# Running two chained products by token half first in a fused four-layer kernel

### What does this kernel compute?

```python
q = _lin_lora(x, _dequant(codes_attn[0], scales_attn[0]), lora_A_h[0], lora_B_attn[0])
k = _lin_lora(x, _dequant(codes_attn[1], scales_attn[1]), lora_A_h[1], lora_B_attn[1])
v = _lin_lora(x, _dequant(codes_attn[2], scales_attn[2]), lora_A_h[2], lora_B_attn[2])
attn = (q + k + v) / 3.0
o = _lin_lora(attn, _dequant(codes_attn[3], scales_attn[3]), lora_A_h[3], lora_B_attn[3])
x1 = x + o
g = _lin_lora(x1, ...)          # 512 -> 1792
u = _lin_lora(x1, ...)          # 512 -> 1792
h = silu(g) * u
d = _lin_lora(h, ...)           # 1792 -> 512
return x1 + d
```

### What does the change do?

The list of (j, hf) pairs is turned to hf first. It orders the ring, the placing of the products, and the counts of the semaphores that VectorE waits on. The wait of the first o product, which was for the last four products of m, all halves, becomes two: the first product of each half waits for the four m products of that half. The first g products do the same with o. The order of g and u stays as it was.

```diff
-        j_hf = [(j, hf) for j in range(KC) for hf in range(HF)]
+        j_hf = [(j, hf) for hf in range(HF) for j in range(KC)]
...
                 for kind, j, hf in taken_at.get(qq, []):
                     key = (kind, j, hf)
                     tokens = slice(512 * hf, 512 * hf + 512)
-                    i = j * HF + hf
+                    i = j * HF + hf if kind == "g" else j_hf.index((j, hf))
                     if kind == "m":
                         dve.wait_ge(S("m_high"), i + 1)
...
                     elif kind == "o":
                         weights_ready(7)
+                        if j == 0:
+                            for k in range(KC):
+                                ring_main.wait_read(pe, ("m", k, hf))
                         if (j, hf) == (0, 0):
-                            for i in range(len(j_hf) - 4, len(j_hf)):
-                                ring_main.wait_read(pe, ("m", *j_hf[i]))
                             pe.wait_ge(S("consts"), 16 * 6)
...
                         weights_ready(N_ATTN + 2 * c + 1)
-                        if (j, hf) == (0, 0):
-                            for i in range(len(j_hf) - 4, len(j_hf)):
-                                ring_main.wait_read(pe, ("o", *j_hf[i]))
+                        if j == 0:
+                            for k in range(KC):
+                                ring_main.wait_read(pe, ("o", k, hf))
```

### Where does the old version spend its time?

How to read it: one execution, slowest core, us unless ns; L and a number is a source line. 1 busy time by engine, 2 the same in 40 slices (tenths; PEclk the granted TensorE clock), 3 DMA queues, 4 the chain that set the end, 5 groups by cost and what they waited for, 6 DMA issues and landing times.

```text
span 873.3 us, 10528 instructions
## 1 busy us (share of the span) xinstructions
PE 753.9 (86%) x4094; PEld 351.5 (40%) x4094; DVE 584.3 (67%) x1014; ACT 418.6 (48%) x573; POOL 6.3 (1%) x18
## 2 busy tenths in 40 slices
PE   0137789999999889999777899999978999999996
PEld 0113334444444345454543434333224444444443
DVE  5899697998964456864676776767758644554334
ACT  4999698999972312221100244554732322222222
POOL 0200000000000000000000000000000000000000
PEclk9857899999999989999878899999989999999999
DMA  9852232423410510315220810000250000000000
GB/s 297 234 154 83 72 92 78 121 84 97 121 49 0 193 51 4 108 15 116 33 26 23 163 62 3 2 2 1 98 193 1 1 13 13 12 4 10 13 13 24
DMA packets 24576, 58.47 MB, mean 67 GB/s; under 512 B 4416, under 2 KB 11904, under 8 KB 22128
## 3 DMA queue, kind: packets, MB, share of 16 engines
q1 hardware_dynamic: 23952, 54.78, 22.8%
q0 software_dynamic: 576, 3.03, 1.4%
HBM read 52.26 MB, written 5.54 MB: 66 GB/s over the span
## 4 chain that ended last, share of the span: by engine, by line
PE 73%; DVE 14%; ACT 6%; DMA 3%; issue 3%; SPq 1%; DVEq 0%; ACTq 0%
PE psum L1248 44%; PE psum L1425 7%; PE psum L1388 4%; ACT arena L629 4%; PE psum L1507 3%; PE psum L1352 3%; DVE arena L1067 3%; DVE arena L861 3%; PE psum L1492 2%; PE psum L1239 2%; DMA arena<-in_lora 2%; ACT arena L615 2%; PE psum L1409 2%; PE psum L1389 1%; PE psum L1467 1%
## 5 line engine op out<-in xcount | busy, mean ns | idle before, releaser
L1248 PE MATMUL psum<-arena 128*128 128x512 f16 (+3 forms) x2096 | 416.4, 358 | 20.2 <-DVE arena L861 14.2
L1248 PEld LDWEIGHTS psum<-arena 128*128 128x128 f16 x2096 | 191.3, 99 | 242.5 <-issue 21.1
L629 ACT ACTIVATE arena<-arena 128x1024 f32<-128x1024 f32 x174 | 169.9, 1050 | 6.8 <-DVE arena L879 6.7
L1067 DVE TENSOR_REDUCE arena<-psum 128x1 f32<-128x512 f32 (+3 forms) x176 | 108.4, 638 | 48.2 <-PE psum L1389 46.4
L782 ACT ACTIVATE arena<-psum 128x1024 f32<-128x1024 f32 x80 | 80.4, 1022 | 67.0 <-PE psum L1494 34.2
L1223 DVE TENSOR_TENSOR arena<-arena 128x512 f32<-128x512 f32 x56 | 38.7, 691 | 86.4 <-ACT arena L810 86.1
L615 ACT ACTIVATE arena<-psum 128x512 f16<-128x512 f32 (+1 forms) x74 | 39.3, 559 | 116.3 <-PE psum L1352 53.4
L810 ACT ACTIVATE arena<-psum,arena 128x512 f32<-128x512 f32 x64 | 43.6, 685 | 93.1 <-PE psum L1248 90.3
L1388 PE MATMUL psum<-arena 80*128 80x128 f16 (+3 forms) x256 | 73.4, 326 | 10.0 <-DVE arena L1067 7.9
L861 DVE SCALAR_TENSOR_TENSOR arena<-psum,arena 128x512 f16<-128x512 f32 (+1 forms) x74 | 45.7, 642 | 53.8 <-ACT arena L615 53.8
L615 ACT ACTIVATE arena<-arena 128x512 f16<-128x512 f32 (+5 forms) x65 | 56.0, 897 | 35.1 <-DVE arena L995 17.2
(11 more groups left out here) (96 smaller groups left out, 632.5 us busy)
## 6 DMA issues: line engine op xcount, KB each, us to landing
arena<-in_w_e SPq DMA_DIRECT2D x8, 1024.0 KB, 4.9
arena<-in_codes_gu SPq DMA_DIRECT2D x14, 512.0 KB, 6.9
arena<-in_codes_attn SPq DMA_DIRECT2D x8, 512.0 KB, 11.5
arena<-in_x SPq DMA_DIRECT2D x4, 1024.0 KB, 8.4
arena<-q_half SPq DMA_DIRECT2D x32, 128.0 KB, 4.4
arena<-in_scales_gu SPq DMA_DIRECT2D x14, 256.0 KB
arena<-in_codes_down SPq DMA_DIRECT2D x7, 512.0 KB, 6.8
arena<-in_scales_down SPq DMA_DIRECT2D x14, 256.0 KB
```

The lines of the kernel that those rows point to most:

```text
L629: nc.scalar.activation(WB[n % 8], WB[n % 8], ACT.Prelu, bias=bias, scale=scale, alpha=slope).then_inc(S("line"), 1)
L1067: V.tensor_reduce(MX[:, tt, h:h + g], ring_max.at(key)[:, 0:g * w].rearrange("p (g w) -> p g w", g=g), AX_X, ALU.max).then_inc(ring_max.fr ...
L1248: ins = mm(dst, l, r, start=(i == 0), stop=(i == len(pairs) - 1))
```

### How fast was the old version?

| | |
|---|---|
| time, median of 3 runs | 875.75 us (874.63 to 877.47) |
| the profiled execution | 875.49 us, span 873.3 us |
| mean granted TensorE clock | 0.947 |
| TensorE matmul busy | 753.9 us, 86% |
| VectorE busy | 584.3 us, 67% |
| ScalarE busy | 418.6 us, 48% |
| products and other matmuls of L1248 | 2096, 416.4 us |

### What did the forecast say?

TensorE was taken to set the pace, stopped twice: 5.07 + 3.40 us idle plus 2.9 + 1.7 us of lower clock make 13.1 us. Less 1 us for short stops, 875.75 - 12.1 = 863.6 us, range 860.5 to 868.5.

### What happened to the run time?

Faster: a run takes 1.6% less time than it did.

The changed kernel takes 861.24 us (861.1 to 862.25), against 876.36 us (874.63 to 877.47) for the kernel before in the same session: ratio 0.9839, 95% interval 0.982 to 0.9858. That is faster: by about 14 us by the ratio, while the two medians lie 15.1 us apart. The profiled execution took 861.33 us, with a span of 859.1 us.

The account below looks back on a forecast made before the run.

Parts of the forecast that it names:

- two stops: TensorE idle 5.07 us ahead of the first o product and 3.40 us ahead of the first g product, both removed.
- price of 13.1 us: TensorE's gain from m into g without a stop: 5.07 + 3.40 idle plus 2.9 + 1.7 at the lower clock.
- the 1 us taken off for ScalarE: Among g and u: 1 us deducted for short stops, as four PSUM banks should take up most of TensorE's lead.
- the clock's part of the price: Matmuls at the lower clock behind the stops: 2.9 us lost ahead of 84 others, 1.7 us in the 72 from 132.01.
- a serial tail: TensorE stands still ahead of o and g until ScalarE and VectorE split the last product, not for lack of work.
- ScalarE could move forward by 10.6 us at most: ScalarE waits for TensorE 9.9 and 3.1 us in this stretch; about 2.4 us inside m stays.
- TensorE would run some 2.5 us further ahead of it: From 150 to 240 us ScalarE is as full as TensorE, so TensorE's lead over it grows by some 2.5 us.
- The rival: TensorE stops for a bank twice among g and u, 16 us against the 12.1 gained, about 880 us; slower overall: 0.02.

### Why was the prediction right?

The forecast was 863.6 us, in a range of 860.5 to 868.5; measured were 861.24 us against 876.36, and in a second session 862.18 against 875.65. The forecast had TensorE run from m through o into g without its two stops, and take the idle time and the slow matmuls behind them out of the launch. That held, and its price of 13.1 us came within 0.2 us in the stage, from the middle of m to the end of g and u. One term, the 1 us taken off for ScalarE, was wrong, and the clock's part of the price was near in part by luck, as said below.

**The main cause.** The first o product reads only half 0 of m, and the first g product only half 0 of o, but in the kernel before each waited until ScalarE and VectorE had split the last block of half 1 as well (written its high and its low float16 part). TensorE stood still for 5.07 us ahead of o and for 3.40 us ahead of g. Both stops are gone: from 71 to 136 us TensorE has no gap. With the waits for all blocks put back and only the new order kept, both stops came back (5.07 and 3.41 us), and the kernel took 875.51 us, ratio 1.0009. With only the second stop put back it took 868.81 us, ratio 0.9916, and the stage became 6.5 us longer than in the changed kernel.

**What the stops consisted of.** The prediction called them a serial tail. The rows of the kernel before show that splitting the last block was the smaller part (start us, us, what):

```profile
93.35 2.94 ACT L629 ACTIVATE arena<-arena 128x1024 f32<-128x1024 f32 x3
96.19 1.99 ACT L615 ACTIVATE arena<-arena 128x1024 f16<-128x1024 f32 x2
98.08 0.58 ACT L615 ACTIVATE arena<-psum 128x512 f16<-128x512 f32 x1
98.70 0.69 DVE L861 SCALAR_TENSOR_TENSOR arena<-psum,arena 128x512 f16<-128x512 f32 x1 [1.53 <-ACT arena L615]
```

TensorE ended m at 94.69 us, but ScalarE, in its program order, first decoded weights of later products, until 98.08 us: 3.4 us of the stop. The high and the low part of the last block took the 1.3 us behind that. Ahead of g it was VectorE, which decoded until 131.08 us, after ScalarE had written the high part by 129.24. The change leaves this decoding where it is and gives TensorE other work meanwhile. Whether moving it behind the last block would have brought as much was not tried.

**The clock behind the stops.** I priced it at 2.9 and 1.7 us: 14 matmuls in 5.97 us and 72 in 17.39, where full clock gives about 3.1 and 15.7. Behind the first stop the granted clock of the kernel before was 0.50, the level of 1.2 GHz (last column but two):

```profile
100.00:101.00 1.00, 1.00 (x4) 0.32 (x3) 1.00 (x2) 1.00 (x2) 0.00 (x0) 0.50 0.00 0
```

Filling the stops of the kernel before with matmuls of no use, the waits left in place, gave 3.18 and 15.70 us, so 4.5 us less in the two rows. In the two traces, about a third of the 13.3 us is clock, and two thirds are idle time. That the clock's part was so near owes something to luck: it was read from one execution, and in the trace with the new order and the old waits, behind stops of the same length, the same two rows lost 1.4 and 1.3 us, not 2.8 and 1.7. The Trainium skill (page "TensorE: Matmul & The Clock Gate", section "Wait — 56ns, not 53.3ns?") gives 426.7 ns and 215.7 ns from start to start at 512 columns for the two levels; here 72 matmuls at full clock take 15.54 us in the chain of waits (rows below), 216 ns each, and behind the first stop of the kernel before twelve steps from start to start are 426 or 427 ns, so the trace agrees. The chain of waits of the changed kernel (start us, us, what):

```profile
117.17 18.56 PE psum L1248 x86
...
136.59 15.54 PE psum L1248 x72
```

**The sum of the stage.** For TensorE 13.1 us was forecast, and 13.3 us were measured from the middle of m to the end of g and u. It wasn't given back: the last stage starts and ends 14.2 us earlier. The two profiled executions lie 14.2 us apart; 0.4 us of that was gained ahead of the stage and 0.5 us behind it, where the change takes no wait away and the forecast had nothing. Two traces of the changed kernel differ there by as much: the first 48 matmuls of m took 11.91 and 12.81 us.

**The step that failed.** I said that ScalarE could move forward by 10.6 us at most, that TensorE would run some 2.5 us further ahead of it, and took 1 us off for short stops. The first was exceeded only a little (11.0 us: its waits for TensorE in this stretch fell from 9.9 + 3.1 to 2.0), the second was right (2.4 us, below), and the third didn't follow: there were no short stops. ScalarE's first step on g (L692) in the kernel before and then in the changed one:

```profile
136.48 0.60 ACT L692 ACTIVATE arena<-psum 128x512 f32<-128x512 f32 x1 [3.11 <-PE psum L1248]
```

```profile
125.23 0.60 ACT L692 ACTIVATE arena<-psum 128x512 f32<-128x512 f32 x1
```

It came 11.25 us earlier. Before, it waited for TensorE; after, TensorE is ahead. The g product was complete at 122.8 us (26 of the 86 matmuls at 0.216 us from 117.17, by the chain of waits), so ScalarE was 2.4 us late. But its bank is next needed by the third g and u pair, 36 matmuls later at 130.5 us, and ScalarE was done at 125.8: 4.7 us to spare. The tightest bank was that of the third g product, with 3.4 us. From 118 to 278 us in the changed kernel ScalarE waits for g products only from 236 us on, and TensorE's matmuls wait once, behind the last of g and u, where the down product begins:

```profile
ACT arena L692 <- PE psum L1248: 6.5, 6, 1.6
...
PE psum L1410 <- DVE arena L977: 2.4, 1, 2.4
```

TensorE and ScalarE were both full here and didn't stop each other, as the banks between them covered the lag. I should have worked out that slack from the four banks rather than taking a microsecond off because both engines were busy for 30.00 of 30 us. Nor did ScalarE set the end of the stage: with the old wait ahead of g put back, TensorE started g after a stop of 3.70 us, and the whole stage ended later by that and the clock's share.

**Order or waits.** The prediction spoke of the change as one thing. With the waits split and the old order kept, the kernel took 864.78 us beside 862.18 us for the changed one. The kernel before took 875.65 us beside them. So the split waits carry about 11 of the 13.5 us of that session, and the order adds 2.6 us, of which 1.2 us are two stops of 0.46 us and what goes with them. The other 1.4 us comes behind the stage, and its cause stays open. The order alone carries nothing. The reason lies in the old order itself: its last product but one already completes half 0, so a wait for that half alone ends 0.46 us after m does.

**The rival.** TensorE stopping for banks at two places among the g and u products, at about 880 us, didn't come about: it stopped for none.

### What carries over to other kernels?

Where one product contracts over all blocks of another, let its first half wait for the blocks of that half alone, before anything is reordered; then order the products so that the last block's tail lies under work that doesn't need it. Look at what the splitting engines do during the stop, too; here most of it was other work placed ahead of the splitting. Price such a stop as its idle time plus the matmuls behind it at the lower clock, and take the second part as a range, since it differs between runs of the same stop. Before taking time off because the next engine is full as well, count the time until each bank is needed again against how late that engine is, and take the tightest.

### What did the runs show of the hardware?

The price of a stop in clock isn't fixed by its length. Behind a stop of 5.07 us, 14 matmuls took 5.97 us in the kernel before and 4.58 us with the new order and old waits; behind stops of 3.40, 3.41 and 3.70 us, 72 took 17.39, 17.02 and 18.30 us. Stops of 0.46 us cost nothing in clock (14 in 3.18 us). Behind one and the same stop of 2.42 us, ahead of the down product, 60 matmuls took 13.11 us in the kernel before and 14.80 us in the changed one, and in a second trace of the changed kernel 13.11 us again. In five of the eight traces some of these 60 ran at the lower clock, in three none. The granted clock (last column but two) of the changed kernel there, by microsecond:

```profile
274.00:275.00 1.00, 0.84 (x4) 0.42 (x5) 0.00 (x0) 0.98 (x1) 0.00 (x0) 1.00 1.03 314
275.00:276.00 1.00, 1.00 (x5) 0.39 (x4) 0.99 (x1) 0.00 (x0) 0.00 (x0) 0.68 0.99 305
276.00:277.00 1.00, 1.00 (x4) 0.41 (x3) 1.00 (x1) 0.24 (x1) 0.00 (x0) 0.50 0.93 367
...
278.00:279.00 1.00, 1.00 (x4) 0.40 (x3) 0.97 (x3) 0.46 (x1) 0.00 (x0) 0.61 0.96 393
279.00:280.00 1.00, 1.00 (x7) 0.45 (x5) 0.49 (x1) 0.00 (x0) 0.00 (x0) 1.00 0.99 418
```

TensorE was at 2.4 GHz when it started again at 274.15 us, and fell to 1.2 GHz more than a microsecond later, while it was at full work, until about 279 us. That this stop brought the drop isn't shown, as no run filled it. For the stop of 3.40 us ahead of g one did, and there the drop came late as well: in the kernel before, the first three steps from start to start behind it take 0.215 us, and seven of the next nine 0.427 us. So a drop needn't coincide with the idle time that brings it. The Trainium skill (page "TensorE: Matmul & The Clock Gate", section "What's actually happening") says that the number of slow matmuls at a kernel's start varies from run to run of the same kernel, with 6, 11 or 14 measured. The traces agree in kind: two traces of the changed kernel differ by 1.69 us behind this one stop (14.80 and 13.11 us), and the first 48 matmuls of m took 12.24 us in the kernel before, 11.91 and 12.81 us in the two traces of the changed one.
